# Row maxima of two heads turned by one matmul, and the order of all steps laid out anew

## The diff under test

An mr step turns the maxima of both heads with two matmuls instead of four: the stationary operand holds the two parts of two heads (4 columns instead of 2), so four rows of PSUM come out, and ACT writes all four into rows 96 to 99 of q_stack for both heads. Rows 96 to 99 of k_stack pick the right two: for even heads rows 96 and 97 hold -16 and the others 0, for odd heads the other way round. They come from a table minus_m whose rows alternate (made on DVE from the identity), by four transfers instead of three. The constant is added in POOL's scaling instead of a row of its own. expo reads 100 rows instead of 99. Two memsets on POOL go.

```diff
-STACK_ROWS = MAX_END + 1
+STACK_ROWS = SPLIT_ROWS + 4
...
-        mhl = sb("row_max_parts", [P, H, 2, 2], F16)
+        mhl = sb("row_max_parts", [P, 2, H, 2], F16)
...
-                    for row in range(SPLIT_ROWS, STACK_ROWS):
-                        sp.dma_start(k_flat[row:row + 1, :], minus_m[:, :]).then_inc(rows_set, 16)
+                    for row in range(4):
+                        sp.dma_start(k_flat[SPLIT_ROWS + row:SPLIT_ROWS + row + 1, :],
+                                     minus_m[1 - row // 2:1 - row // 2 + H, :]).then_inc(rows_set, 16)
...
-                    for h in (2 * i, 2 * i + 1):
-                        for t in range(2):
-                            frm, to = q_cols(t)
-                            last = pe.matmul(
-                                ps_fill[SPLIT_ROWS:MAX_END, bank, (h % 2) * NQ + to.start:(h % 2) * NQ + to.stop],
-                                mhl[:, h, t, :], ident16[:, frm], start=True, stop=True,
-                                tile_position=(0, SPLIT_ROWS))
+                    for t in range(2):
+                        frm, to = q_cols(t)
+                        last = pe.matmul(ps_fill[SPLIT_ROWS:STACK_ROWS, bank, to], mhl[:, t, 2 * i:2 * i + 2, :],
+                                         ident16[:, frm], start=True, stop=True, tile_position=(0, SPLIT_ROWS))
...
-                    nc.scalar.activation(q_stack[SPLIT_ROWS:MAX_END, 2 * i:2 * i + 2, :],
-                                         ps_fill[SPLIT_ROWS:MAX_END, bank, 0:2 * NQ]
-                                         .rearrange("p (h n) -> p h n", h=2), ACT.Copy).then_inc(shift_rows, 1)
+                    nc.scalar.activation(q_stack[SPLIT_ROWS:STACK_ROWS, 2 * i:2 * i + 2, :],
+                                         ps_fill[SPLIT_ROWS:STACK_ROWS, bank, 0:NQ].unsqueeze(1)
+                                         .to_broadcast([4, 2, NQ]), ACT.Copy).then_inc(shift_rows, 1)
...
-                nc.gpsimd.tensor_scalar(mx[:, h2, :], mx[:, h2, :], 1.0 / M_SCALE, None, ALU.mult) \
+                nc.gpsimd.tensor_scalar(mx[:, h2, :], mx[:, h2, :], 1.0 / M_SCALE, -SHIFT, ALU.mult, ALU.add) \
```

The three tables are replaced by others with the same steps in another order, on every engine; the kinds of step and their work stay. Of SP's part one line of each OPENING:

```diff
-    piece_sum.15@0 part.2@0 max.10@0 max.11@0 shift_rows.0@0 part.3@0 part.4@0 split.1@0 k.1@1 split.2@0 stat.1@2
+    load.4@0 w_hi.10@0 k.2@0 load.5@0 load.6@0 k.3@0 piece_sum.4@0 w_hi.11@0 w_lo.5@0 load.7@0 piece_sum.5@0 k.4@0
```

More of the change, by code:

```diff
@@ L50 @@
[L50 to L59, removed]
@@ L65 @@
[L65 to L74, removed]
@@ L75 @@
[L75 to L104, removed]
@@ L110 @@
-    reload.15@0 ctx.0@3 vc.3@1 part.31@1 take.9@1 max.31@1 part.32@1 f1_hi.6@0 kq.0@2 part.33@1 cx_lo.0@3 split.7@1
-    max.0@2 f1_hi.7@0 expo.38@1 xx.0@3 f2.1@0 expo.39@1 cx.2@3 norm.7@3 norm.5@3 vc.0@2 score.3@2 vc.1@2 part.34@1
-    cx_lo.1@3 expo.40@1 part.35@1 cx.3@3 take.10@1 expo.41@1
+    load.0@0 bias_sum.0@0 stat.6@0 stat.7@0 load.1@0 stat.0@0 turn_bias.0@0 stat.1@0 load.2@0 x.0@1 stat.2@0
+    norm.0@0 norm.6@0 stat.3@0 w_hi.0@0 w_hi.1@0 stat.4@0 norm.7@0 xx.0@0 cx.0@0 norm.1@0 stat.5@0 rstd.0@0 w_hi.2@0
@@ new lines @@
+    expo.22@0 split.4@0 part.15@0 norm.3@2 part.16@0 max.21@0 take.4@0 kq.2@0 v_lo.0@1 k_hi.5@1 expo.23@0 norm.4@2
+    v.2@1 pv.6@0 expo.24@0 score.26@0 kq.3@0 shift_rows.0@0 load.11@0 part.17@0 part.18@0 max.22@0 load.12@0
+    ternary.3@0 max.23@0 part.19@0 vc.0@0 load.13@0 part.20@0 norm.6@2 v.3@1 max.24@0 load.14@0 ctx.0@2 ternary.4@0
+    part.21@0 mr.5@0 score.27@0 norm.5@2 expo.25@0 expo.26@0 max.25@0 v_lo.1@1 take.5@0 split.5@0 k_hi.6@1 expo.27@0
+    pv.7@0 k_hi.7@1 ternary.5@0 v_lo.2@1 load.15@0 part.22@0 part.23@0 v.4@1 expo.28@0 max.26@0 part.24@0 v_lo.3@1
@@ new lines @@
+    take.6@0 expo.29@0 score.28@0 pv.8@0 vc.1@0 ternary.6@0 part.25@0 max.27@0 part.26@0 part.27@0 take.7@0
+    ternary.7@0 part.28@0 v_lo.4@1 max.28@0 part.29@0 ternary.8@0 take.8@0 expo.30@0 expo.31@0 v.5@1 score.29@0
+    expo.32@0 score.30@0 expo.33@0 pv.9@0 cx.0@2 score.31@0 xx.0@2 score.0@1 pv.10@0 mr.6@0 part.30@0 split.6@0
+    x.0@2 expo.34@0 reload.0@0 max.29@0 expo.35@0 part.31@0 expo.36@0 score.1@1 cx.1@2 expo.37@0 cx.2@2 part.32@0
+    max.30@0 reload.1@0 vc.2@0 norm.7@2 reload.2@0 v_lo.5@1 pv.11@0 score.2@1 expo.38@0 xx.1@2 expo.39@0 score.3@1
```

212 lines of the change are left out of this document (129 added, 83 removed).

## What the kernel has to compute

```python
x = x + tanh(g_xattn) * attention(layernorm(x), ctx, Wq, Wk, Wv, Wo, biases, norm gains)
x = x + tanh(g_ffn) * ffn(layernorm(x))
# attention: softmax(Q K^T * 32**-0.5) V, then Wo; Q from normed x, K and V from normed ctx
# ffn: relu(x @ tern(W1).T + b1) @ tern(W2).T + b2
# tern(W) = clip(round(W / (mean(abs(W)) + 1e-5)), -1, 1)
```

## Where the time went without the edit

| what | us |
|---|---|
| three timed runs | 966.1, 971.6, 974.96; median 971.6 |
| profiled execution, its own time | 969.31 |
| its span, first to last instruction | 967.4 |
| mean granted TensorE clock | 0.98 of full speed |
| PE busy | 902.7 (93% of the span) |
| DVE busy | 734.4 (76%) |

### Its profile

The page is one execution under the profiler, slowest core; times in us unless marked ns, Lnnn a source line. Parts: engine busy times, 40 slices in busy tenths (PEclk is TensorE's granted clock), DMA queues, the critical chain, the costliest instruction groups (busy, mean ns, idle before and its releaser), DMA issues.

```text
span 967.4 us, 22558 instructions
## 1 busy us (share of the span) xinstructions
PE 902.7 (93%) x8996; PEld 694.0 (72%) x8996; DVE 734.4 (76%) x1376; ACT 644.1 (67%) x1330; POOL 303.1 (31%) x519
## 2 busy tenths in 40 slices
...
GB/s 270 139 228 222 180 110 195 165 135 1 8 138 153 24 2 92 101 127 1 32 113 175 2 2 105 109 106 1 43 102 90 2 2 144 62 29 2 24 19 20
DMA packets 52104, 84.02 MB, mean 87 GB/s; under 512 B 6520, under 2 KB 33592, under 8 KB 51000
## 3 DMA queue, kind: packets, MB, share of 16 engines
...
...
## 4 chain that ended last, share of the span: by engine, by line
PE 78%; DVE 9%; DMA 5%; SPq 3%; ACT 3%; issue 1%; POOL 1%; DVEq 0%; ACTq 0%; POOLq 0%
PE ps_fill L477 49%; PE ps_pv L524 8%; PE ps_score L492 7%; PE ps_exp L508 7%; PE ps_fill L534 4%; DMA ctx_raw<-ctx_in 2%; DVE row_max L785 2%; SPq L398 2%; DVE p_parts L793 2%; PE ps_fill L583 2%; DMA h_parts<-w2t 2%; DMA k_stack<-k_stage_lo 1%; SPq L407 1%; DVE ctx_t_lo L870 1%; DVE bn L825 1%
## 5 line engine op out<-in xcount | busy, mean ns | idle before, releaser
L793 DVE TENSOR_TENSOR p_parts<-ps_exp,p_parts 125x448 f16<-125x448 f32 x384 | 231.4, 617 | 61.5 <-ACT ps_exp L664 59.5
L785 DVE TENSOR_REDUCE row_max<-ps_score 128x1 f32<-128x750 f32 x256 | 238.7, 933 | 47.4 <-PE ps_score L492 46.6
L663 ACT ACTIVATE p_parts<-ps_exp 125x448 f16<-125x448 f32 x384 | 209.1, 544 | 94.6 <-PE ps_exp L508 81.0
L664 ACT ACTIVATE ps_exp<-ps_exp 125x448 f32<-125x448 f32 x384 | 211.2, 550 | 0.0
L492 PE MATMUL ps_score<-k_stack,q_stack 96*128 96x375 f16 x512 | 126.7, 329 | 13.2 <-DVE row_max L785 12.2
L508 PE MATMUL ps_exp<-q_stack,k_stack 99*125 99x224 f16 x768 | 128.0, 266 | 9.3 <-DVE p_parts L793 6.3
L524 PE MATMUL ps_pv<-v_now,p_parts 125*128 125x66 f16 x3072 | 115.3, 194 | 2.4 <-DVE p_parts L793 1.9
L477 PE MATMUL ps_fill<-w_ternary,h_parts 128*128 128x256 fp8e4 x1024 | 116.6, 273 | 0.0
L524 PEld LDWEIGHTS ps_pv<-v_now,p_parts 125*128 125x128 f16 x3072 | 110.0, 98 | 8.3 <-DVE p_parts L793 2.1
L508 PEld LDWEIGHTS ps_exp<-q_stack,k_stack 99*125 99x125 f16 x768 | 88.0, 138 | 33.8 <-DVE p_parts L793 9.3
L477 PEld LDWEIGHTS ps_fill<-w_ternary,h_parts 128*128 128x128 f16 x1024 | 99.7, 98 | 13.2 <-DVE ctx_t_lo L870 1.2
...
## 6 DMA issues: line engine op xcount, KB each, us to landing
k_stack<-k_stage_hi SPq DMA_DIRECT2D x64, 187.5 KB, 2.7
...
k_stack<-k_stage_lo SPq DMA_DIRECT2D x32, 187.5 KB, 2.9
...
```

The costliest lines, as they stand in the source:

```text
L663: nc.scalar.activation(ph[0:KR, unit, :], ps_exp[0:KR, u, 0:2 * NQ], ACT.Exp, scale=EXP_SCALE)
L664: nc.scalar.activation(ps_exp[0:KR, u, 0:2 * NQ], ps_exp[0:KR, u, 0:2 * NQ], ACT.Exp, scale=EXP_SCALE).then_inc(exp_done, 1)
L785: nc.vector.tensor_reduce(mx[:, i // 2, i % 2:i % 2 + 1], ps_score[:, :, 0:KH], AX.XY, ALU.max) \
L793: nc.vector.tensor_tensor(pl[0:KR, unit, :], ps_exp[0:KR, u, 0:2 * NQ], ph[0:KR, unit, :], ALU.subtract).then_inc(p_split, 1)
```

## Forecast, written ahead of the run

PE was taken to bound the rounds, DVE 113 to 200 us, neither 88 to 113. mr 5.0 plus opening 6.0, all else 0, made 11.0 us; 969.31 less that is 958.3, forecast 958 us, range 946 to 969.

## Timing with the edit

Change in run time: -0.75%.

The changed kernel takes 965.5 us (median of 6 runs, 960.84 to 966.38); the kernel before, timed beside it and counting the three runs above, 972.63 (6 runs). The ratio is 0.9925, interval 0.9898 to 0.9953: faster by 0.75%. Forecast were 958 us, 1.4% under the median of 971.6. The sign is right and 965.5 lies inside the range, but outside the band of 954 to 961 that was given the largest chance: the gain is 7.1 us, about half of the 13.6 forecast, and less than the 1% that the prediction held for the least that a measurement tells. The profiled execution is one of the six runs and took 963.93 us.

What follows compares the result with a forecast made beforehand.

Steps and rivals of the forecast that it cites:

- What bounds the kernel: PE bounds the middle rounds, DVE bounds 113 to 200 us, and neither bounds 88 to 113 us.
- mr, 5.0 us: Halved columns save 0.095 us per mr: 4.6 us over batches 1 to 6, 0.4 in batch 7, 0 in batch 0.
- The bound of 0.14 us: Upper bound of the saving per mr, if everything in it and not only its columns is halved.
- Opening, 6.0 us: New order before 113 us: 8.1 us from waits and DVE work gone, 2.1 taken back; bounds 0 and 8.1.
- The two waits: In the opening DVE waits 3.27 us for batch 2's context and 2.64 for batch 0's kq.3; both go, 5.9 us.
- Rivals 1 and 4: 1: opening's gain given back by late pieces, 964 us, chance 0.18; 4: mr waits for POOL's split, 965 us, 0.08.
- Rounds, 0: PE has no gap in the rounds, so reordering the same steps can only keep that or lose: 0.
- ending, 0: Steps from 832.30 to 914.90 laid out anew, not priced from rows: gain at most 11.3 us, loss as much, value 0.
- rival 2: In the rounds DVE waits w for late contexts, PE and ACT behind it: 958.3 + 5w, 983 at w 4.9; chance 0.06.
- The base: The sum was taken from the profiled execution, 969.31 us, 2.3 us under the median of three timed runs, 971.6.

Runs made afterwards that it cites:

- e1: The changed kernel's code (mr with two matmuls) walked in the step order of the kernel before; ratio to the kernel before 0.9967.
- e7: New mr and new order up to f2.3 of batch 0, all the rest in the order of the kernel before; ratio to the kernel before 0.9935.
- e12: The kernel of e7 timed once more; ratio to the kernel before 0.9916.
- e9: e1 with kq.2 and kq.3 of batch 0 earlier on SP, and batch 2's statistics and batch 1's q cast behind two parts on DVE; ratio to before 0.9964.
- e10: The changed kernel itself, unaltered, run again for a second profile; ratio to the kernel before 0.9940.
- e4: Changed kernel with the old step order from the last part to f2.3 of batch 0, SP as changed; ratio to the kernel before 1.0013.
- e3: Changed kernel with six expo steps of the ending running their two matmuls three times over; ratio to the kernel before 0.9941.
- e5: Changed kernel with only store.0@5 and xb.0@6 moved on SP behind vc.2@7; ratio to the kernel before 0.9943.
- e2: Changed kernel with the steps of its ENDING put back into the order of the kernel before; ratio to the kernel before 0.9991.
- e6: e2 with SP's order from kq.0@7 on also as in the kernel before; ratio to the kernel before 0.9941.

## Looking back

### Which steps of the prediction held, and which failed

- **What bounds the kernel:** right. PE is full in the rounds, and most of their shortening is PE work that left (0.6 of 0.8 us in e1).
- **mr, 5.0 us:** the unit was right (0.099 us saved against 0.095), the count was not. e1 measures 3.2 us (1.7 to 4.8): 0.6 a round instead of 0.76, because q and pv hold longer, which leaves next to nothing for batches 1 and 7, for which 1.2 were counted. The bound of 0.14 us is out. By the Trainium skill ("TensorE: Matmul & The Clock Gate", "Back-to-back issue gap"), with about 81 ns from one matmul of 128 columns to the next, an estimate for the two matmuls is 0.16 us; the 0.099 measured do not bear it out here.
- **Opening, 6.0 us:** the step that failed most. The two waits went where the text said, but the opening is worth 3.1 us (e7) to 5.0 (e12) over e1. The sum priced each wait as if taking it away were worth its length, 3.27 and 2.64, together 5.9; e9 takes both away, but for 0.4 us, and is worth 0.3 us. In its rows DVE then waits for scores and for ACT's lift instead; that these are what holds it back is argued, not shown. The moves pay only together with the rest of the new order, which the sum did not ask of them. It also took a lead of DVE for a gain of PE: of the 6.8 us in the first profile, 2.6 at most reach it. By the windows under e10 the stretch behind, from the last part to f2.3 of batch 0, is 4.5 us longer than before: PE is busy for 3.0 us more, which is half of the 6.0 us at half clock, and idle for 1.5 more. The prediction had no term for either. e4 shows only that the old order there is no cure.
- **Rivals 1 and 4:** their times, 964 and 965, lay nearest to the result, by chance: neither mechanism happened. The first named late pieces, but the comparison came 10 us earlier; for the fourth, an mr that waits for POOL's split, no such wait stands in PE's rows.
- **Rounds, 0 and ending, 0:** right in time, by e7 and e12 beside the changed kernel (0.9925 and 0.9940), but the rounds are a sum of two things, as told below under rival 2. The ending's profile is 2 to 3 us worse than in the kernel before, with half clock (e3) and SP's store ahead of V (e5); the prediction had left both at no price, though SP's queue was one to be read.
- **The base:** 969.31 was a lucky execution. Of 93 runs of the kernel before on four chips (median 972.5) nine were shorter. A sum of 11.0 us taken from 972.5 would have said 961.5; with mr at 3.2 and the opening at 4 it says 965.3.
- **Rival 2, contexts late in the rounds:** it did happen, at a small price. In the seven profiles with the new ROUND (changed kernel, e2 to e6, e10) DVE waits for a context in the rounds of batches 2 and 4, 0.7 to 3.8 us each; these are the contexts of batches 4 and 6, which the prediction had named as standing behind a store. In the profiles with the old ROUND there is no such wait. The round of batch 3, which is free of it, takes 106.4 us in all seven and 106.8 in the old order with the new mr; the longest with such a wait took 110.9 (e3, batch 2). So four rounds take 426.4 to 430.6 us in the new order and 427.2 to 427.5 in the old, and the two effects about cancel.

In that round of e3 the wait reaches PE through parts and maxima, as the rival said (L922 are the statistics, L608 expo, L591 score):

```profile
318.24 0.69 DVE L922 BATCH_NORM_STATS2 bn<-ctx_raw 125x6 f32<-125x512 f32 x1 [3.77 <-DMA ctx_raw<-ctx_in]
```

```profile
319.52 0.41 PE L608 MATMUL ps_exp<-q_stack,k_stack 100*125 100x224 f16 x2 [1.46 <-DVE p_parts L890]
320.83 0.49 PE L591 MATMUL ps_score<-k_stack,q_stack 96*128 96x375 f16 x2 [0.91 <-DVE row_max L882]
```

Behind it the granted clock is at half from 321.4 to 324.8. The new ROUND with these contexts ahead of the stores was not tried.

No version beat the changed kernel clearly: e3, e5, e6, e7 and e12 lie within its interval or overlap it.
